# Splitting the tail of a four-part transformer block into two halves of four batches

## The diff under test

The first half (batches 0 to 3) gets its Sinkhorn steps during context batches 4 to 6: 34 of the 99 on VectorE in the tiles, others on GpSimd in the projection groups. Its mixing runs on GpSimd during batches 6 and 7, through DRAM. Its layernorm and query products stand at the end of the context stage. The Sinkhorn and mixing of batches 4 to 7 become a list of VectorE operations, taken a few at a time beside the feature attention and the feed-forward network of the first half. The tail becomes five blocks: feature attention, feed-forward, queries of the second half, feature attention, feed-forward. The context features are rounded on ScalarE instead of VectorE; the feed-forward weights are loaded and split once for each half, the rounding on ScalarE; each batch's last layernorm is woven into the attention. The diff, cut:

```diff
-EARLY = B - 2
+HB = B // 2
+EARLY = HB
...
+STEP_NORMS = STEPS // 3
+STEP_FIRST = {EARLY: 0}
+FREE_GROUPS = [gi for gi in range(GROUPS) if gi not in ROUND_AFTER]
+GROUP_SLOTS = [(EARLY + 1, gi, i) for gi in FREE_GROUPS for i in range(2)]
+STEP_FIRST[EARLY + 1] = STEP_NORMS + len(GROUP_SLOTS)
+GROUP_NORMS = [STEP_NORMS + k for k in range(len(GROUP_SLOTS))]
+REST = NORMS - 2 * STEP_NORMS - len(GROUP_SLOTS)
+GROUP_SLOTS += [(EARLY + 2, gi, i) for gi in FREE_GROUPS for i in range(2)][:REST]
+GROUP_NORMS += list(range(NORMS - REST, NORMS))
+
+MIX_WEIGHTS_AT = (EARLY + 2, 7)
+MIX_AT = [(EARLY + 2, 8), (EARLY + 2, 20), (EARLY + 3, 0), (EARLY + 3, 14)]
+MIX_OPS = 2 * STREAMS - 1 + 2 * (STREAMS + 1)
+MIX_LINKS = 2
...
+W1_HI_AT, W1_LO_AT = (8, 11, 14, 17, 20, 23, 26, 29), (10, 13, 16, 19, 22, 25, 28, 31)
+ROWS_STATS, ROWS_AGGR, ROWS_VAR, ROWS_ROOT, ROWS_NEWTON, ROWS_NORM = 33, 37, 39, 41, 43, 47
...
+    def norm_part(self, nc, dve, n, part, count):
+
+
+        if part == 0:
+            self.wait_before(dve, n)
+            m = self.sink.rearrange("p b i j -> p b j i") if n % 2 == 0 else self.sink
+            nc.vector.tensor_reduce(self.marginal, m, AX.X, ALU.add).then_inc(self.own, 1)
+        if part == 1:
+            dve.wait_ge(self.own, 2 * count + 1)
+            nc.vector.reciprocal(self.inverse, self.marginal).then_inc(self.own, 1)
+        if part == 2:
+            dve.wait_ge(self.own, 2 * count + 2)
+            spread = self.along_cols if n % 2 == 0 else self.along_rows
+            nc.vector.tensor_tensor(self.sink, self.sink, spread(self.inverse), ALU.mult).then_inc(self.norm_done, 1)
...
+                        for i in range(2):
+                            if isinstance(b, int) and (b, gi, i) in GROUP_SLOTS:
+                                k = GROUP_SLOTS.index((b, gi, i))
+                                sk.normalise(nc, pool, GROUP_NORMS[k], k)
+                            for j, (at, first) in enumerate(MIX_AT):
+                                op = 2 * (gi - first) + i
+                                if isinstance(b, int) and b == at and 0 <= op < MIX_OPS:
+                                    mix_op(j, op)
...
+                        if isinstance(b, int) and b in STEP_FIRST and s < 3 * STEP_NORMS:
+                            own = STEP_NORMS * sorted(STEP_FIRST).index(b)
+                            sk.norm_part(nc, dve, STEP_FIRST[b] + s // 3, s % 3, own + s // 3)
+                        if last:
+                            late_part(s)
...
+                pe.wait_ge(exp_done, STEPS * B)
+                pe.wait_ge(proj_lo, PIECES * B)
+                for i in range(HB):
+                    pe.wait_ge(rows_xn, i + 1)
+                    for k in range(NK):
+                        mm = pe.transpose(ps[:, ROW_BANKS[i], k * T:(k + 1) * T], rows2[i][:, k * 128:(k + 1) * 128], keep["ident"][0:T, 0:T])
+                    mm.then_inc(x2_turned, 1)
...
+                pe.wait_ge(w1_lo_ready, 2 * NK)
+                pe.wait_ge(x2T_ready, HB)
+                for m in range(NK):
+                    late_product(m, Q1_BANKS[m], 0, x2T, q1_done)
+                pe.wait_ge(q1_ready, NK)
+                late_product(0, F_BANKS[0], 1, q1, f_done)
+                late_product(1, F_BANKS[1], 1, q1, f_done)
+                hyper_part(B - 1, HY_TURN)
+                late_product(2, F_BANKS[2], 1, q1, f_done)
+                hyper_part(B - 1, HY_LOGITS)
+                late_product(3, F_BANKS[3], 1, q1, f_done)
...
-def hyper_connection(nc, whole, io, keep):
...
-                MIX_FROM = 20
-                for n in range(NORMS):
-                    mix = n >= MIX_FROM
-                    if n == MIX_FROM:
-                        dve.wait_ge(loaded[0], 48)
-                    m, spread = ((sk.sink.rearrange("p b i j -> p b j i"), sk.along_cols) if n % 2 == 0 else
-                                 (sk.sink, sk.along_rows))
-                    linked(nc.vector.tensor_reduce(sk.marginal, m, AX.X, ALU.add), mix)
-                    linked(nc.vector.reciprocal(sk.inverse, sk.marginal), mix)
-                    linked(nc.vector.tensor_tensor(sk.sink, sk.sink, spread(sk.inverse), ALU.mult), mix)
...
-def layer_norm_turned(nc, name, keep, batches, turn, before, links, x_nT, sync_beside=None, scalar_beside=None, gpsimd_beside=None):
...
-class FeatureQueries:
...
-def attend_features(nc, whole, io, keep):
...
-def feed_forward(nc, whole, io, keep):
...
+RAW_RING, W_RING, H_RING = 3, 4, 3
+CHUNK_IN, CHUNK_ALL = 2 * NK * 128, 2 * NK * 128 + D
+AHEAD_CHUNKS = RAW_RING
+
+SIDE_EARLY, SIDE_STEPS = 10, 2
...
+    def round_features(self, act, b, c):
+
+        f0, n = SB[c]
+        act.wait_ge(self.loaded[c], Q_MOVED + 16 * b + 16)
+        act.wait_ge(self.scored, max(NSB * b + (c + 1 - NSB), 0))
+        self.nc.scalar.activation(self.c_hi[:, c, :, 0:n], self.feats[:, self.slot(b), :, f0:f0 + n], ACT.Copy).then_inc(self.c_hi_ready, 1)
...
+            if t in SPLIT_STEPS:
+                c, ahead = SPLIT_STEPS[t]
+                if b % HB + ahead < HB:
+                    self.round_features(act, b + ahead, c)
...
+    def vector_features(self, dve, b, beside):
+        nc, ps, last = self.nc, self.ps, b % HB == HB - 1
+        self.bank_maximum(dve, b, NSB - 1)
+        self.softmax_bias(dve, b)
+        for t in range(NF):
+            n = FT[t][1]
+            dve.wait_ge(self.n_hi_ready, NF * b + (t + 1))
+            nc.vector.tensor_tensor(self.n_lo[0:n, t % NATURAL_RING, :], ps[0:n, self.N0 + t % 2, :],
+                                    self.n_hi[0:n, t % NATURAL_RING, :].bitcast(F32), ALU.subtract).then_inc(self.n_ready, 1)
...
+            if b % HB >= 1:
+                self.vector_norm(dve, b - 1, t)
+            if b % HB >= 2 and t == NORM_TURN:
+                self.vector_norm_turn(dve, b - 2, self.P_BANK)
+            beside(dve)
...
+    def side_ops(self):
...
+        for n in range(NORMS):
+            for part in range(3):
+                sk.norm_part(nc, dve, n, part, own + n)
+                dve = yield
...
+        for i in range(HB):
+            streams = self.x_rows[:, HB + i, :].rearrange("p (n c) -> p n c", c=SW)
+            for j in range(STREAMS + 1):
+                of, by = ((self.y[:, i, :], keep["h_pp"][:, HB + i, 1, :]) if j == STREAMS else
+                          (self.xn[0:T, i, j * SW:(j + 1) * SW].bitcast(F32), self.h_res[:, i, :, j]))
+                nc.vector.tensor_tensor(self.term[:, :, :], of.unsqueeze(1).to_broadcast([T, STREAMS, SW]),
+                                        by.unsqueeze(2).to_broadcast([T, STREAMS, SW]), ALU.mult).then_inc(self.side_done, 1)
+                side += 1
+                dve = yield
+                dve.wait_ge(self.side_done, side)
+                nc.vector.tensor_tensor(streams, streams, self.term[:, :, :], ALU.add).then_inc(self.side_done, 1)
+                side += 1
+                dve = yield
+                dve.wait_ge(self.side_done, side)
+            self.link(dve, nc.vector.bn_stats(self.stats[:, i, :], self.x_rows[:, HB + i, :]))
+            dve = yield
+            self.link(dve, nc.vector.bn_aggr(self.mv[:, i, :], self.stats[:, i, :]))
+            dve = yield
+        nc.vector.tensor_scalar(self.var[:, :], self.mv[:, :, 1], LN_EPS, None, ALU.add).then_inc(self.norm_var, 1)
...
+    def beside(self, dve, steps):
+        for _ in range(steps):
+            try:
+                self.side.send(dve)
+            except StopIteration:
+                return
...
+    def round_weights(self, act, n):
+        rows, raw, hi = FC[n % NFC][1], self.raw(n), self.weights(self.flat_c[0], n)
+        act.wait_ge(self.raw_in[n % NFC % RAW_RING], self.raw_count(n))
+        if n % NFC >= W_RING:
+            act.wait_ge(self.down_done, n - W_RING + 1)
+        self.nc.scalar.activation(self.inner(hi)[:, :, :, 0:rows], self.inner(raw)[:, :, :, 0:rows], ACT.Copy).then_inc(self.w_hi_ready, 1)
+        self.nc.scalar.activation(hi[0:rows, CHUNK_IN:CHUNK_ALL], raw[0:rows, CHUNK_IN:CHUNK_ALL], ACT.Copy).then_inc(self.w_hi_ready, 1)
...
+def attend_half(t, half):
...
+                beside = lambda dve: t.beside(dve, SIDE_STEPS)
+                t.beside(dve, SIDE_EARLY)
+            else:
+                beside = quiet
+            for c in range(NSB - 1):
+                t.bank_maximum(dve, first, c)
+                if half == 0:
+                    t.beside(dve, SIDE_EARLY)
+            dve.wait_ge(t.rows_in[0], 32)
+            for b in batches:
+                t.vector_features(dve, b, beside)
+            t.vector_norm_turn(dve, last - 1, t.P_BANK)
+            t.update(dve, last)
+            for at in (NORM_STATS, NORM_AGGR, NORM_NEWTON, NORM_ROWS):
+                t.vector_norm(dve, last, at)
+            t.vector_norm_turn(dve, last, t.P_BANK + 1)
+
+        @block.tensor
+        def _(pe):
...
+def feed_half(t, half):
...
+            t.store_out(sp, half)
```

(175 more changed lines are left out.)

1497 lines of the change are left out of this document (710 added, 787 removed).

## The program it belongs to

```python
x = x + tanh(g_xattn[0]) * xattn0(layernorm(x), ctx)   # 16 heads of 96, 4 key heads, keys = ctx and x
x = x + tanh(g_ffn[0])   * hyper(layernorm(x))         # below
x = x + tanh(g_xattn[1]) * xattn1(layernorm(x), ctx)   # one head of 512, the values are ctx itself
x = x + tanh(g_ffn[1])   * swiglu(layernorm(x))        # width 1376

def hyper(x):                                          # 4 streams of 128
    x_norm = rmsnorm(x)
    H_res = sinkhorn_log(x_norm @ W_res.T + base)      # 4x4 per row, 50 steps, tau 0.1
    H_pre, H_post = softmax(x_norm @ W_pre.T + base), softmax(x_norm @ W_post.T + base)
    H_res = (1 - g) * I + g * H_res
    y = einsum(x_streams, H_pre) @ W_branch
    return H_res @ x_streams + H_post * y
```

## Where the time went without the edit

| | value |
|---|---|
| time, median of 3 | 1875.8 us |
| profiled execution, its time / its span | 1876.15 us / 1874.4 us |
| TensorE (PE) busy | 1577.5 us, 84% |
| PE weight loads (PEld) | 1394.0 us, 74% |
| VectorE (DVE) busy | 1216.4 us, 65% |
| ScalarE (ACT) busy | 782.6 us, 42% |
| GpSimd (POOL) busy | 475.1 us, 25% |
| DMA moved | 110.51 MB, mean 59 GB/s |

### One profiled run, no edit

How to read it: one execution, slowest core, us unless ns; L and a number is a source line. 1 busy time by engine, 2 the same in 40 slices (tenths; PEclk the granted TensorE clock), 3 DMA queues, 4 the chain that set the end, 5 groups by cost and what they waited for, 6 DMA issues and landing times. The chain is left out here.

```text
span 1874.4 us, 28241 instructions
## 1 busy us (share of the span) xinstructions
PE 1577.5 (84%) x9112; PEld 1394.0 (74%) x9112; DVE 1216.4 (65%) x2614; ACT 782.6 (42%) x1645; POOL 475.1 (25%) x502
## 2 busy tenths in 40 slices
PE   4889999999999999999999899993006689997998
PEld 4889788888889779789878778871006667776998
DVE  6367577578568668668668558764898367766322
ACT  3235735734734744743743553570101144442111
POOL 2241011011011111101101544550681065533500
PEclk9989999999999999999999899996557799997999
DMA  6734111111111111111012011002300323312300
GB/s 203 183 83 105 34 50 44 31 50 37 38 53 37 38 42 48 38 42 48 19 47 63 15 46 47 10 11 62 104 0 1 127 65 126 127 64 85 97 18 18
DMA packets 104124, 110.51 MB, mean 59 GB/s; under 512 B 38574, under 2 KB 84270, under 8 KB 103598
## 3 DMA queue, kind: packets, MB, share of 16 engines
q1 hardware_dynamic: 103838, 108.64, 20.5%
q10 hardware_dynamic: 144, 0.00, 0.0%
HBM read 90.44 MB, written 18.07 MB: 58 GB/s over the span
## 5 line engine op out<-in xcount | busy, mean ns | idle before, releaser
L862 DVE TENSOR_TENSOR a_p_lo<-a_p,a_p_hi 128x400 fp32r<-128x400 f32 (+1 forms) x416 | 256.0, 624 | 155.5 <-ACT a_p_hi L716 154.2
L141 POOL TENSOR_TENSOR keep_c_lo<-keep_raw,keep_c_hi 128x1024 fp32r<-128x1024 f32 (+1 forms) x48 | 118.8, 2476 | 839.4 <-ACT keep_c_hi L701 588.5
L746 DVE TENSOR_REDUCE a_max<-a_ps 100x2 f32<-100x512 f32 (+1 forms) x448 | 257.6, 612 | 36.4 <-PE a_ps L909 30.9
L711 ACT ACTIVATE a_p<-a_ps 128x400 f32<-128x400 f32 (+1 forms) x416 | 206.8, 497 | 93.5 <-PE a_ps L32 57.4
L716 ACT ACTIVATE a_p_hi<-a_p 128x400 fp32r<-128x400 f32 (+1 forms) x416 | 223.8, 538 | 28.8 <-PE a_ps L32 0.6
L665 ACT ACTIVATE a_k_hi<-a_ps 96x256 fp32r<-96x256 f32 (+3 forms) x288 | 109.3, 380 | 198.1 <-PE a_ps L32 194.6
L909 PE MATMUL a_ps<-a_k_hi,a_q_hi 96*100 96x256 f32 (+1 forms) x768 | 167.9, 288 | 22.3 <-DVE a_max L746 11.1
L30 PE MATMUL a_ps<-keep_c_hi,keep_wk_hi 128*128 128x256 f32 (+1 forms) x576 | 167.8, 291 | 18.9 <-PEq L303 9.9
L737 DVE TENSOR_TENSOR a_k_lo<-a_ps,a_k_hi 96x256 fp32r<-96x256 f32 (+3 forms) x288 | 121.5, 422 | 85.4 <-ACT a_k_hi L665 79.3
L31 PE MATMUL a_ps<-keep_c_lo,keep_wk_hi 128*128 128x256 f32 (+1 forms) x576 | 162.7, 282 | 0.0
L32 PE MATMUL a_ps<-keep_c_hi,keep_wk_lo 128*128 128x256 f32 (+1 forms) x576 | 162.6, 282 | 0.0
(11 more groups left out here) (276 smaller groups left out, 3596.9 us busy)
## 6 DMA issues: line engine op xcount, KB each, us to landing
keep_raw<-in_ctxT SPq DMA_DIRECT2D x40, 512.0 KB, 4.6
keep_feats<-in_ctxT SPq DMA_DIRECT2D x16, 1024.0 KB, 5.3
keep_feats<-in_ctxT SPq DMA_DIRECT2D x8, 840.0 KB, 4.8
a_scale<-recip_scratch SPq DMA_DIRECT2D x32, 150.0 KB, 2.6
q_hi_scratch<-q_q_hi SPq DMA_DIRECT2D x24, 150.0 KB, 2.5
q_lo_scratch<-q_q_lo SPq DMA_DIRECT2D x24, 150.0 KB, 2.5
a_q_hi<-q_hi_scratch SPq DMA_DIRECT2D x8, 450.0 KB, 4.0
a_q_lo<-q_lo_scratch SPq DMA_DIRECT2D x8, 450.0 KB, 5.0
```

What stands on the lines that cost most here:

```text
L141: nc.gpsimd.tensor_tensor(keep["c_lo"][:, slot, :, 0:n], keep["raw"][:, :, 0:n], keep["c_hi"][:, slot, :, 0:n].bitcast(F32), ALU.subtract) ...
L711: nc.scalar.activation(p[0:n, g % 2, :], ps[0:n, S0 + g % 3, 0:G * T], ACT.Exp, scale=scale).then_inc(exp_done, 1)
L746: nc.vector.tensor_reduce(maxima[:, heads[0]:heads[-1] + 1, c], ps[0:T, S0 + n % 3, 0:len(heads) * CHUNKS[c][1]].rearrange("p (h k) -> p h ...
L862: nc.vector.tensor_tensor(p_lo[0:n, s % RING, :], p[0:n, s % 2, :], p_hi[0:n, s % RING, :].bitcast(F32), ALU.subtract).then_inc(p_lo_ready, 1)
```

## Forecast, written ahead of the run

TensorE was taken to pace both attentions, with the Sinkhorn chain stalling it between them. Stall -109, VectorE beside attention +24, seams +25, mixing +7, small operations +5, first half's queries -12: -60 us, so about 1815 us (1780 to 1848).

## On the chip

The kernel now needs 1.9% more time.

The kernel with the change takes 1913.3 us, the median of 4 runs (1907.64 to 1918.61). The kernel before, timed beside it, takes 1876.1 us. The ratio is 1.0186, 95% interval 1.0163 to 1.0209. The change makes the kernel slower, by about 37 us.

What follows compares the result with a forecast made beforehand.

Steps and rivals of the forecast that it cites:

- The stall that was to go: Sinkhorn chain between context and feature attention, 1290 to 1405 us: TensorE's 109 us stall lies wholly on the path, -109 us.
- The second seams, +25 us: Tail in two halves: about two more seams, each with refilled queries, scores and weights and the clock regained, +25 us.
- small operations, +5 us: Context attention: the small operations added there cost +5 us.
- 54 operations a batch of at most 0.26 us each, +24 us: First half's attention: normalisation on VectorE, some 12 us a batch, makes batches VectorE-bound at about 29 us; +24 us for four.
- the way to the slow side: First half's attention: small VectorE operations delay TensorE's subtraction, 38 us a batch, seams 30 us; about 1890 us; slower 0.06.
- The mixing beside the feed-forward: First half's feed-forward: VectorE's mixing beside it costs +7 us.

## Review

### Why the prediction was wrong

The forecast was 1815 us, faster with a chance of 0.92; measured were 1913.3 us against 1876.1 us, slower by a ratio of 1.0186 (1.0163 to 1.0209).

**The main cause.** In three places the change holds up the in-order queues that feed TensorE: twice by serial normalisation and mixing woven into stages that TensorE paced, once by a rounding that waits for a late load. With all three taken away the kernel took 1775.0 us instead of 1913.3. One by one: without the 65 normalisation steps in the context attention's projection groups 1874.6 us (39 us); with each bank of context features loaded again as soon as its own tiles were turned 1880.5 us (33 us); without VectorE's normalisation and mixing beside the first half's attention and feed-forward 1857.3 us (56 us).

**The stall that was to go: right.** The forecast took 109 us of idle TensorE out of the path. It went. The time outside the attention and the feed-forward, from the end of the context attention on, was 602 - 182 - 159 = 261 us before and is 604 - 277 - 196 = 131 us after, 130 us less. Two gains in it were not forecast: the last batch's row work in front of the stall, 22 us, went too, and the second half's queries take 39 us instead of 46.

**The second seams, +25 us: too small.** The forecast added two more pauses between stages, in which TensorE waits for refilled queries, scores and weights. The stretches between the stages came to 20 us more (42 us before, 62 us after), but the stages themselves also grew by being done twice. With the three costs taken away, the two attentions, the two feed-forwards and the seams around them took 432 us, against 383 us before in one piece. That is some 50 us, twice the forecast; no run shows what makes it up.

**The context attention: the step "small operations, +5 us" failed.** It came to 41.5 us, of which 39 us were the steps in the groups. The operations are small (0.2 to 0.3 us), but each step goes from GpSimd to VectorE and back in 1.27 us or more. The kernel before had one step in a group, in its last batch; the change has two, and for the second VectorE stands and waits, with the maximum and the subtraction that TensorE needs behind it. With one step in each group of batch 5 instead of two, and none behind it, the kernel took 1877.6 us; one step cost that batch 5.4 us, two cost 34.5 us. The forecast counted busy time; what counted was how often the chain comes round within one group.

**VectorE beside the first half's attention: the step "54 operations a batch of at most 0.26 us each, +24 us" failed in its price.** These are the normalisation steps of the second half. Left out, this work gave back 36 us of the attention alone. The count was right (some 58 ran in a batch); the price came from a stage in which GpSimd ran operations of about 1 us. Beside the attention GpSimd subtracts banks for 4.5 us at a time, and did so in the kernel before: the forecast's own row shows it busy for 16.83 us in 4 operations. A VectorE operation with two SBUF inputs that meets one stands until it ends: the multiply took 0.22 us alone, 3.53 us when it started 1 us into a subtraction of 4.50 us, and 0.63 us on average. Operations that read PSUM or have one input kept their time. With GpSimd's subtraction cut to 16 of 512 columns in three batches, and VectorE's list unchanged, the first half's attention (from its first turning of features to the feed-forward's first product) fell from 174.5 to 148.1 us, 4.3 us of it from a shorter wait of TensorE for GpSimd itself. So at least 22 of the 36 us are this standing still. The Trainium skill, in the page "SBUF — State Buffer", section "SBUF: two separate sides", calls the port pair that VectorE and GpSimd share "an exclusive lock, not a bandwidth split", held for the whole instruction, for a VectorE operation in a 2-port mode, or with two SBUF inputs beside a GpSimd operation that reads SBUF. The trace agrees: the multiply that met a 4.50 us subtraction ended 0.08 us after it. The forecast named this queue as the way to the slow side, at 38 us a batch, and gave any slower time a chance of 0.06. The first two batches took 50 and 45 us, with the late load on top; the third, which has no late load, took 34.4 us against the forecast's 29, and 26.5 us without the added work.

**The features' load: not in the forecast at all, and 33 us.** The diff shows it: loads by bank became loads after the whole batch, and the rounding that waits for them went to ScalarE's queue, ahead of that batch's own last copies. Four waits of 9 us followed, two in each half. The second half's attention has none of the added work and still took 129.4 us; with the load gated by bank it took 109.2 us. The forecast had no term for the second half's attention.

**The mixing beside the feed-forward: right in kind, too small.** Forecast +7 us, measured 22 us (110.8 us with, 88.8 us without), 17 of the 99 normalisation steps included, which had not fitted beside the attention. Twelve operations a chunk were a fixed quota, whatever TensorE needed next, and their adds took 0.69 us alone and up to 2.76 us beside GpSimd's weight splitting. How much of the 22 us is collision and how much is the number of operations was not separated.

**What stays open.** The runs took the three costs away partly by leaving work out. Whether all of the work fits without them (one step a group over more batches, the adds on inputs that do not meet GpSimd) was not tried.

### What to carry to other kernels

Before a serial chain is spread under a busy stage, ask of each operation not how long it takes but how long it waits at the head of its in-order queue, and what that queue owes TensorE next: a chain over two engines can be taken only as often as it comes round, here once in a group and not twice. A buffer that is refilled must be gated by the part that is free, and no engine should be told to wait for it before it has done the work that frees it. Take the price of an operation from a stretch where its neighbours are those of its new place.

### What the runs showed of the hardware

A VectorE operation with two SBUF inputs that starts inside a GpSimd subtraction or multiply stands until that one ends, however small it is, while others run at full pace beside it: the subtraction from PSUM (128 x 512) took 0.67 us clear of GpSimd and 0.68 us beside it, the multiply of 100 x 64 from SBUF 0.22 us and 1.82 us on average. GpSimd stands in its turn: a subtraction of 1.29 us took 1.72 us where an add of VectorE had come in before it. The granted clock also followed the gaps: the first half's attention ran at a mean of 0.80 after the change, with pauses of 4.6 to 12.3 us in it, and at 0.90 with the three costs taken away; the attention in one piece before had 0.99. So each pause costs more than its own length: before the 12.04 us pause the granted clock stood at 1.00 (2.4 GHz) and a matmul of 512 columns took 0.39 us, right behind it at 0.50 (1.2 GHz) and 0.63 us.
